# A graph network of four layers on one core: the 512-column matmuls take the high and the low part of their operand in turns of 16 columns

### What is the reference?

```
h = relu(layernorm(x)); x = x + layer0(h, adj)     # (adj @ (h @ Wn.T) / deg, with h) @ lin.T
h = relu(layernorm(x)); x = x + layer1(h, adj)     # relu(new_adj @ (tanh(h @ Wp + b) @ Wg) + b)
h = relu(layernorm(x)); x = x + layer2(h, adj)     # relu(adj @ x' + node @ b), x' from 32 matrices
h = relu(layernorm(x))                             # layer 3, A = adj scaled by degree on both sides
h1 = h @ W1 + b1;   n1 = layernorm(relu(A @ h1) + h1)
h2 = n1 @ W2 + b2;  n2 = layernorm(relu(A @ h2) + n1)
h3 = n2 @ W3 + b3;  x = x + layernorm(relu(A @ h3) + n2)
```

### Which lines change?

The operand of the 512-column matmul is described with one more dimension: 16 columns of one part, then the same 16 columns of the other, sixteen times over. The bank is written in the same order, so every sum lands in the column where it was before. The matmuls, their weights, their number and all that reads the bank stay as they are, and so do all other passes.

```diff
+TURN = 16
...
         def both_parts(p, j):
 
             if p in IN_OTHER:
-                return bass.AP(LOW_HIGH, j * F, [[away + T * F, P], [away, 2], [1, F]])
-            return bass.AP(H, j * HC, [[T * HC, P], [F + ONE, 2], [1, F]])
+                return bass.AP(LOW_HIGH, j * F, [[away + T * F, P], [TURN, F // TURN], [away, 2], [1, TURN]])
+            return bass.AP(H, j * HC, [[T * HC, P], [TURN, F // TURN], [F + ONE, 2], [1, TURN]])
...
                         else:
-                            mm = nc.tensor.matmul(pacc[s][:, :], lhs, both_parts(p, b), start=begin,
-                                                  stop=end and j == HB - 1)
+                            into = bass.AP(pacc[s], 0, [[2 * F, P], [TURN, F // TURN], [F, 2], [1, TURN]])
+                            mm = nc.tensor.matmul(into, lhs, both_parts(p, b), start=begin, stop=end and j == HB - 1)
```

### Where does the old version spend its time?

How to read it: one execution, slowest core, us unless ns; L and a number is a source line. 1 busy time by engine, 2 the same in 40 slices (tenths; PEclk the granted TensorE clock), 3 DMA queues, 4 the chain that set the end, 5 groups by cost and what they waited for, 6 DMA issues and landing times.

```text
span 2273.4 us, 42771 instructions
## 1 busy us (share of the span) xinstructions
PE 2241.7 (99%) x13827; PEld 1983.6 (87%) x13827; DVE 1698.6 (75%) x3397; ACT 879.2 (39%) x1147; POOL 261.8 (12%) x336
## 2 busy tenths in 40 slices
PE   8999999999999999999999999999999999999998
PEld 6899998999988888888888888888888888888887
DVE  6787878988876666666667666667777777778887
ACT  5444447777730000000003444444444444443332
POOL 5000002443400000000000000000000000002221
PEclk9999999999999999999999999999999999999999
DMA  3444443545410000000102545545455554556664
GB/s 138 145 150 150 150 150 122 168 163 174 141 49 19 10 19 10 19 19 10 70 0 79 183 172 170 183 168 169 163 177 170 173 169 162 178 168 219 218 210 135
DMA packets 63052, 292.18 MB, mean 129 GB/s; under 512 B 7264, under 2 KB 20608, under 8 KB 62848
## 3 DMA queue, kind: packets, MB, share of 16 engines
q1 hardware_dynamic: 52832, 282.03, 36.9%
q10 hardware_dynamic: 10144, 9.31, 1.2%
HBM read 284.49 MB, written 6.82 MB: 128 GB/s over the span
## 4 chain that ended last, share of the span: by engine, by line
PE 92%; DVE 2%; issue 1%; DMA 1%; ACT 1%; ACTq 0%; POOL 0%; POOLq 0%; DVEq 0%
PE bank L1398 30%; PE bank L1429 27%; PE bank L1440 20%; PE bank L1425 7%; PE bank L1426 7%; PE bank L1487 1%; DVE LO L953 1%; DMA adj_top<-X 1%; PE bank L1689 0%; PE bank L1461 0%; ACT H L675 0%; DMA SHIFT<-in_be 0%; DVE RAW L945 0%; PE bank L1653 0%; PE bank L1451 0%
## 5 line engine op out<-in xcount | busy, mean ns | idle before, releaser
L1398 PE MATMUL bank<-EHI,H 128*128 128x512 f32 x1664 | 521.9, 394 | 1.3 <-DVE ACC L1260 1.0
L1260 DVE SCALAR_TENSOR_TENSOR ACC<-bank,NODE,ACC 128x256 f32<-128x256 f32 x806 | 352.3, 479 | 179.7 <-PE bank L1398 165.1
L1398 PEld LDWEIGHTS bank<-EHI,H 128*128 128x128 f32 x1664 | 312.6, 188 | 75.7 <-issue 1.4
L1440 PE MATMUL bank<-H,LO 128*128 128x256 f32 (+1 forms) x2704 | 365.9, 285 | 0.0
L1440 PEld LDWEIGHTS bank<-H,LO 128*128 128x128 f32 x2704 | 341.9, 189 | 6.2
L584 ACT ACTIVATE HI<-RAW 128x1664 fp32r<-128x1664 f32 x156 | 248.6, 1594 | 231.3 <-PE bank L1429 134.4
L1429 PE MATMUL bank<-LOW_HIGH,HI 128*128 128x512 f32 x1352 | 333.2, 395 | 2.3 <-DVE LOW_HIGH L1083 2.3
L552 POOL TENSOR_TENSOR RSTD<-VE,HALF 128x1 f32 (+1 forms) x130 | 125.2, 963 | 1814.8 <-DVE VE L999 1814.8
L1429 PE MATMUL bank<-H,HI 128*128 128x512 f32 x1352 | 332.5, 395 | 0.7 <-DVE H L1083 0.7
L1425 PE MATMUL bank<-H,HI 128*128 128x258 f32 (+1 forms) x1326 | 327.3, 287 | 1.8 <-DVE H L1130 1.3
L1398 PE MATMUL bank<-ELO,H 128*128 128x512 f32 x832 | 327.6, 394 | 0.0
(11 more groups left out here) (177 smaller groups left out, 2544.0 us busy)
## 6 DMA issues: line engine op xcount, KB each, us to landing
RAW<-in_adjb SPq DMA_DIRECT2D x156, 832.0 KB, 4.4
RAWX<-in_adjb SPq DMA_DIRECT2D x52, 832.0 KB, 4.4
RAWY<-in_adjb SPq DMA_DIRECT2D x52, 832.0 KB, 4.5
RAWZ<-in_adjb SPq DMA_DIRECT2D x52, 832.0 KB, 4.4
EW<-in_e_w SPq DMA_DIRECT2D x16, 512.0 KB, 3.5
adj_top<-X ACTq DMA_DIRECT2D x26, 128.0 KB, 6.0
XL<-adj_top SPq DMA_DIRECT2D x26, 128.0 KB, 4.1
out<-XL ACTq DMA_DIRECT2D x26, 128.0 KB, 2.4
```

What stands on the lines that cost most here:

```text
L1260: nc.vector.scalar_tensor_tensor(out=ACC[:, t, :], in0=source, scalar=column(NODE[:, t, :], 2 * i + k), in1=ACC[:, t, :], op0=ALU.mult, op ...
L1398: mm = nc.tensor.matmul(psum, lhs(l, a), rhs(r, a), start=a == 0 and i == 0, stop=a == C - 1 and i == 2)
L1440: mm = nc.tensor.matmul(pacc[s][:, 0:w], LO[:, q, j * P:(j + 1) * P], H[:, b, 0:w] if p == LAYER0 else high_part(p, b), start=False, stop= ...
```

### What were the times without the change?

| | |
|---|---|
| time, median of 3 (lowest to highest) | 2273.43 us (2272.93 to 2273.44) |
| the profiled execution: time, span of its trace | 2275.19 us, 2273.4 us |
| granted TensorE clock, mean | 0.998 of full speed |
| TensorE matmuls: busy, number | 2241.7 us (99%), 13827 |
| TensorE weight loads: busy, number | 1983.6 us (87%), 13827 |
| VectorE busy | 1698.6 us (75%) |
| ScalarE busy | 879.2 us (39%) |
| GpSimd busy | 261.8 us (12%) |
| HBM | 284.49 MB read, 6.82 MB written, 128 GB/s over the span |
| chain of waits, by engine | TensorE 92%, VectorE 2%, all others under 2% each |

### What happened to the run time?

Change in run time: +0.55%.

The changed kernel takes 2285.61 us (median; 2284.13 to 2286.56) against 2273.22 us: 12.4 us or 0.55% slower, ratio 1.0055 with a 95% interval from 1.0041 to 1.0069. The profiled execution took 2284.13 us, its trace spans 2282.3 us, and the granted clock is 0.998 as before.

The account below looks back on a forecast made before the run. The prediction took TensorE's matmuls to bound the four changed stages, so the time each of 2704 matmuls gains or loses decides; 0 ns x 2704 left 2273 us, with a range from 2237 to 2308 us.

Parts of the forecast that it names:

- What bounds the stages: In the four changed stages TensorE almost alone makes the chain; the 512-column matmuls hold 57.5%, the 256-column ones 28.8%.
- jumps are free, 0 ns: Likeliest case for the 512-column matmuls of the four stages: 0 ns x 2704, 2273 us; chance within 0.2%: 0.38.
- rival of one cycle for each jump: In the 512-column matmuls, 30 more jumps cost 12.5 ns, x 2704 = 34 us: 2307 us; chance of slower 0.33.
- Distance and start nothing seen: In operand reads of 512-column matmuls, distance between parts and start cost nothing seen: 232 ns in one run, 233 far apart.
- The strongest way to the other side: In 512-column matmuls, turns hide a memory step per 16 columns: 13 ns, x 2704 = 36 us less, 2237 us; faster 0.29.

### Why the forecast of no change was wrong

**The main cause.** Reading the operand in turns of 16 columns makes each 512-column matmul that reads from H, where the two parts lie 1040 bytes apart, about 10 ns longer: 3.14 to 3.15 us for thirteen instead of 3.00 to 3.02. Two of the four changed stages, LAYER2 and LAYER3B, read from H, 1352 matmuls, and TensorE is the chain there. From its first changed matmul to its last, LAYER2 takes 277.1 us instead of 270.5 and LAYER3B 266.1 instead of 261.7: 11.0 us of the 12.4 measured. The other 1.4 us are located in no stage; the four executions of the changed kernel spread over 2.4 us. The other two stages read from the far pair LOW_HIGH, whose parts lie 80288 bytes apart, and kept their 3.03 us. With only the read in turns the kernel took 2284.74 us with the same 3.14 us in the stages of H, which took 277.1 and 266.2 us; with only the write in turns it took 2274.92 us with 3.00.

**What bounds the stages: right.** The forecast put TensorE's matmuls on the chain in all four stages, so that nanoseconds of a matmul come through times their number. They did, but for a part in LAYER3B: 1352 x 10 ns would be about 14 us, and some 2 us came back from six small matmuls of every second tile, which took 0.86 us before and take 0.69 to 0.70 now.

**The step that failed: "jumps are free, 0 ns".** It was drawn from a matmul that reads 512 columns in one run (232 ns) and one with a single jump between two far parts (233 ns), from which it took a price under 1.3 ns for a jump, and then zero as the likeliest. Thirty jumps more multiply whatever hides in that difference: to be sure of 0.2% of the time, 4.5 us, over 2704 x 30 jumps one had to know the price of a jump to 0.06 ns, and no row of the kernel before says that. Measured, 30 more jumps cost about 10 ns in H, a third of a nanosecond each on average, and 62 more (turns of 8 columns) about 18 ns. The forecast's rival of one cycle for each jump, 12.5 ns for a matmul, has the right sign, and its size is near that of H by luck: in the far pair the same 30 jumps cost nothing. Its 34 us were too many because it counted all 2704 matmuls alike.

**"Distance and start nothing seen": right for straight reads, wrong for turns.** Read straight through, thirteen took 3.00 to 3.04 us in H and in the far pair, also with 8 columns instead of 4 between the parts of H, which changes the distance in both. In turns the same 512 columns took from 2.94 to 3.18 us, by place. With turns of 16 columns the far pair came out without loss, 3.03 us, only where it happened to lie: with its far part moved by 16 to 832 bytes, and what lies behind it moved too, it paid 3.12 us and more.

**The strongest way to the other side, 13 ns less for each matmul because turns hide a step of the memory: not seen in this layout.** With what lies behind the far pair, weights included, moved by 32 bytes, a matmul in turns there took 227 ns (2.94 to 2.96 us for thirteen) instead of 233, less than half of that gain. Whether the turns or the shift alone gave it isn't shown, since the straight read wasn't measured with that shift. The whole kernel then took 2275.85 us in one run, since H still lost 10 ns.

**Two plausible causes that fell.** Runs that begin off a multiple of 32 bytes: with all runs of H on such multiples thirteen still took 3.14 us, and with odd rows off and even rows on, the odd ones took 3 ns more, where this cause asked for 20 (in the changed kernel, where even and odd rows are off alike, 4). Parts that lie near each other: pairs 80304 to 81120 bytes apart pay as well, 3.12 us and more.

**What stays open.** Why a read in turns takes longer, and which relation of addresses sets the time. What TensorE reads in these matmuls are the operand and the weights HI, and moving what lies behind the pair, without the pair, changed the time; a clash between the reads of the two is one candidate, but the weights were not moved alone, and this is argued, not shown. The addresses alone don't settle it either: with the far part and what lies behind it both moved by 32 bytes, one half of a tile took 3.16 us in LAYER3A and 3.12 in LAYER3C, from the same buffers. A kernel with H placed so that it gains wasn't tried.

### What carries over to other kernels?

A price that is invisible with one jump in a read says nothing about thirty: where 2704 matmuls stand on the critical path, one nanosecond of each is 2.7 us, so a bound of "under 1.3 ns for a jump" is no reason to forecast zero. Read a matmul's operand straight through unless a run shows the gain in the very layout used; the time of a read in turns went from 3.03 to between 2.94 and 2.96 us for thirteen with a shift of 32 bytes in buffers that the read's operand doesn't lie in. When some stages lose and others don't, compare where their operands lie before blaming the instruction, and test the read and the write apart.

### What did the runs show of the hardware?

- A 512-column fp32r matmul took 231 to 234 ns straight, and in turns 227 to 250 ns by place and number of jumps (averages of thirteen), all at the full granted clock of 2.4 GHz (1.00 in the windows of these stages). From 256 columns (119 ns) to 512 (232 ns) the time rises by 113 ns, 1.06 cycles of 2.4 GHz for each column more, even when they are read straight; the order and place of a read make it smaller or larger. The Trainium skill (TensorE: Matmul & The Clock Gate, section "Wait — 56ns, not 53.3ns?") gives 215.7 ns from start to start for 512 columns at that clock; no matmul of 512 columns in these runs came so low, the shortest took 221 ns from start to start.
- Writing a bank in 32 runs of 16 columns cost nothing: 3.00 and 3.03 us for thirteen, as with a straight write. The Trainium skill (PSUM — Partial Sum Buffer, section "Specifications (TRN2)") says that any access pattern that isn't contiguous slows matmuls significantly; for runs of 16 columns the trace doesn't agree, and the measurement decides.
- The times from start to start repeat from tile to tile, position by position: 240, 240, 240 ns in the far pair at 80704 bytes; 227, 227, 227 at 80288 with the shift of 32 bytes. In H the three runs with that shift show the same sequence in the middle of a half of LAYER2, 245, 237, 245, 242, 246, 248 ns, within a nanosecond. So chance traffic of other engines is not what delays these reads; traffic that returns with every tile is not ruled out. That addresses alone decide is not shown: in one of those runs the same buffers took 3.16 us for thirteen in one pass and 3.12 in another.
